# A block pipeline of two turns, and the last odd block added into the even accumulator

## The edit

The second products of a block come two turns after the first ones (four before), and the transposition of h one turn after (two before); the ScalarE copies are moved to match. The loop has two turns less at its end. Blocks 77 and 78, the last two, are both scattered into accumulator 0, each waiting for the scatter just before it, and the load of accumulator 1 waits for the odd scatters up to block 75 alone.

```diff
-            sp.wait_ge(FF["r", "y_ready"], BLK)
-            for k in (1, 0):
-                for i in range(k, YR, 2):
-                    sp.wait_ge(scattered[i], 16 * ((BLK + YR - 1 - i) // YR))
+            for k, upto in ((1, BLK - 2), (0, BLK)):
+                for i in range(YR):
+                    if upto == BLK or i % 2:
+                        sp.wait_ge(scattered[i], 16 * ((upto + YR - 1 - i) // YR))
@@ gpsimd
-                if i >= 2:
-                    pool.wait_ge(scattered[(i - 2) % YR], 16 * ((i - 2) // YR + 1))
+                back = 1 if i >= BLK - 2 else 2
+                if i >= back:
+                    pool.wait_ge(scattered[(i - back) % YR], 16 * ((i - back) // YR + 1))
                 pool.indirect_dma_start(
-                    acc_dram[i % 2], bass.IndirectOffsetOnAxis(...),
+                    acc_dram[i % 2 if i < BLK - 2 else 0], bass.IndirectOffsetOnAxis(...),
@@ run_blocks
-            END = BLK + 4
+            END = BLK + 2
@@ scalar
                 if has(2):
-                    act.wait_ge(FF["r", "hT_ready"], i - 1)
-                    need(act, FF["r", "y_ready"], i - 3)
-                    act.activation(h_r[0:IH, u % 2]..., HT[u % 2][0:IH, 0:2 * P],
+                    act.wait_ge(FF["r", "y_ready"], i - 1)
+                    j = u - 2
+                    need(act, scattered[j % YR], 16 * ((i - 2) // YR if m is None else m + j // YR))
+                    act.activation(y_rows[:, j % YR], YB[u % 2][:, 0:C], ACT.Copy).then_inc(y_staged, 1)
+                if has(1):
+                    act.wait_ge(FF["r", "hT_ready"], i)
+                    need(act, FF["r", "y_ready"], i - 2)
+                    act.activation(h_r[0:IH, (u + 1) % 2]..., HT[(u + 1) % 2][0:IH, 0:2 * P],
                                    ACT.Copy).then_inc(FF["r", "hhi_ready"], 1)
-                if has(4):
-                    act.wait_ge(FF["r", "y_ready"], i - 3)
-                    j = u - 4
-                    need(act, scattered[j % YR], 16 * ((i - 4) // YR if m is None else m + j // YR))
-                    act.activation(y_rows[:, j % YR], YB[u % 2][:, 0:C], ACT.Copy).then_inc(y_staged, 1)
@@ tensor
-                if has(4):
+                if has(2):
                     slot = slots["second"][n]
-                    pe.wait_ge(FF["r", "hhi_ready"], i - 3)
-                    need(pe, y_staged, i - 5)
+                    pe.wait_ge(FF["r", "hhi_ready"], i - 1)
+                    need(pe, y_staged, i - 3)
                     products(YB[u % 2][:, 0:C], ...)
-                if has(2):
-                    pe.wait_ge(FF["r", "h_ready"], i - 1)
-                    need(pe, FF["r", "hhi_ready"], i - 3)
-                    h_turn("r", (u + 2) % 4, HT[u % 2])
+                if has(1):
+                    pe.wait_ge(FF["r", "h_ready"], i)
+                    need(pe, FF["r", "hhi_ready"], i - 2)
+                    h_turn("r", (u + 3) % 4, HT[(u + 1) % 2])
```

More of the change, by code:

```diff
@@ L521, in _ @@
                 pool.wait_ge(y_staged, i + 1)
-                if i >= 2:
-                    pool.wait_ge(scattered[(i - 2) % YR], 16 * ((i - 2) // YR + 1))
+                back = 1 if i >= BLK - 2 else 2
+                if i >= back:
+                    pool.wait_ge(scattered[(i - back) % YR], 16 * ((i - back) // YR + 1))
                 pool.indirect_dma_start(
-                    acc_dram[i % 2], bass.IndirectOffsetOnAxis(ap=row_ids[:, i:i + 1].bitcast(U32), axis=0),
+                    acc_dram[i % 2 if i < BLK - 2 else 0], bass.IndirectOffsetOnAxis(ap=row_ids[:, i:i + 1].bitcast(U32), axis=0),
                     y_rows[:, i % YR, :], None, compute_op=ALU.add).then_inc(scattered[i % YR], 16)
@@ L641, in turn @@
                 if has(2):
-                    act.wait_ge(FF["r", "hT_ready"], i - 1)
-                    need(act, FF["r", "y_ready"], i - 3)
-                    act.activation(h_r[0:IH, u % 2].rearrange("p c t -> p (c t)"), HT[u % 2][0:IH, 0:2 * P],
-                                   ACT.Copy).then_inc(FF["r", "hhi_ready"], 1)
-                if has(4):
-                    act.wait_ge(FF["r", "y_ready"], i - 3)
-                    j = u - 4
-                    need(act, scattered[j % YR], 16 * ((i - 4) // YR if m is None else m + j // YR))
-                    act.activation(y_rows[:, j % YR], YB[u % 2][:, 0:C], ACT.Copy).then_inc(y_staged, 1)
+                    act.wait_ge(FF["r", "y_ready"], i - 1)
[5 more added lines that the diff above has]
+                    need(act, FF["r", "y_ready"], i - 2)
+                    act.activation(h_r[0:IH, (u + 1) % 2].rearrange("p c t -> p (c t)"), HT[(u + 1) % 2][0:IH, 0:2 * P],
+                                   ACT.Copy).then_inc(FF["r", "hhi_ready"], 1)
             run_blocks(act, turn)
@@ L779, in head @@
                 count = UN if m is not None else 1
-                for stage, at in (("first", i), ("second", i - 4)):
+                for stage, at in (("first", i), ("second", i - 2)):
                     if m is None and not 0 <= at < BLK:
```

## The program it belongs to

```python
scores = softmax(xt @ Wg.T)                       # 16 experts
gidx = top_k(group_scores, 2); topi = top_k(masked, 4)
combine = zeros((T, E)).at[arange(T)[:, None], topi].add(weights)
h = silu(einsum('td,eid->eti', xt, W1)) * einsum('td,eid->eti', xt, W3)
expert_out = einsum('eti,edi->etd', h, W2)
y = einsum('etd,te->td', expert_out, combine)
z = silu(xt @ Ws1.T) * (xt @ Ws3.T) @ Ws2.T       # shared experts
return y + z
```

## Where the time went without the edit

| | |
|---|---|
| median of 3 runs | 408.9 us (408.72 to 415.05) |
| the profiled execution | 409.83 us, span 407.8 us, mean granted clock 0.938 |
| PE busy | 310.1 us (76%) |
| POOL busy | 224.2 us (55%) |
| DVE busy | 197.7 us (48%) |
| ACT busy | 160.5 us (39%) |

### Its profile

The page is one execution under the profiler, slowest core; times in us unless marked ns, Lnnn a source line. Parts: engine busy times, 40 slices in busy tenths (PEclk is TensorE's granted clock), DMA queues, the critical chain, the costliest instruction groups (busy, mean ns, idle before and its releaser), DMA issues.

```text
span 407.8 us, 6393 instructions
## 1 busy us (share of the span) xinstructions
PE 310.1 (76%) x1460; PEld 230.2 (56%) x1461; DVE 197.7 (48%) x593; ACT 160.5 (39%) x461; POOL 224.2 (55%) x217
## 2 busy tenths in 40 slices
PE   0311386796795787889999999999999999999000
PEld 0211354484474565667777777777777777776000
DVE  6699999999999558412222222212222222221055
ACT  3623346241331322245544445544555444554000
POOL 4202222277177277762877887786666666667600
PEclk9999998899599799999999999999999999999655
DMA  7997985022023023734768777776766667654598
GB/s 228 307 308 222 304 276 178 27 97 98 11 99 112 0 111 112 219 111 96 132 125 134 134 138 137 129 139 113 116 110 107 106 106 108 107 63 51 55 322 305
DMA packets 41875, 57.65 MB, mean 141 GB/s; under 512 B 4807, under 2 KB 37703, under 8 KB 41167
## 3 DMA queue, kind: packets, MB, share of 16 engines
q1 hardware_dynamic: 24463, 33.78, 29.3%
q0 software_dynamic: 15216, 21.55, 28.7%
q10 hardware_dynamic: 2176, 2.10, 1.5%
HBM read 29.18 MB, written 28.23 MB: 141 GB/s over the span
## 4 chain that ended last, share of the span: by engine, by line
PE 58%; DVE 28%; DMA 6%; issue 3%; ACT 3%; SPq 1%; POOL 0%; DVEq 0%; POOLq 0%; ACTq 0%
PE bank L670 43%; DVE den L951 6%; PE bank L675 5%; PE bank L664 4%; PE bank L724 3%; DMA acc_rows<-y_rows,row_ids 3%; DMA acc_in<-acc_rows 2%; DVE stats L840 2%; DVE bb L932 2%; DVE h L909 1%; DVE den L942 1%; DVE aa L935 1%; DVE num L955 1%; DVE num L947 1%; DVE base L918 1%
## 5 line engine op out<-in xcount | busy, mean ns | idle before, releaser
L524 POOL DMA_INDIRECT acc_rows<-y_rows,row_ids x79 | 123.2, 1559 | 60.6 <-DMA acc_rows<-y_rows,row_ids 21.9
L670 PE MATMUL bank<-w_raw,x_r 128*128 x316 | 106.7, 460 | 0.0
L513 POOL DMA_INDIRECT expert_rows<-rows_x,posi x64 | 64.2, 1002 | 43.4 <-DVE posi L1061 25.2
L1151 DVE COPY row_ids<-g_rows 128x1 int32 (+1 forms) x79 | 12.2, 154 | 151.6 <-ACT h L638 151.6
L670 PE MATMUL bank<-w_raw,h_r 88*128 x316 | 81.5, 380 | 0.1
L670 PEld LDWEIGHTS bank<-w_raw,h_r 88*128 88x128 f32 x316 | 59.7, 190 | 20.7 <-issue 0.5
L670 PEld LDWEIGHTS bank<-w_raw,x_r 128*128 128x128 f32 x316 | 53.8, 190 | 17.0 <-issue 0.3
L670 PE MATMUL bank<-w_raw,s_x 128*128 128x352 f32 x128 | 50.8, 524 | 2.2 <-DVE h L912 2.2
L638 ACT ACTIVATE h<-bank 128x176 f32<-128x176 f32 x79 | 25.1, 318 | 61.5 <-PE bank L670 61.5
L644 ACT ACTIVATE h_r<-bank 88x256 f32<-88x256 f32 x79 | 30.0, 380 | 37.3 <-PE bank L675 37.3
L675 PE MATMUL bank<-ident,h 128*88 128x128 f32 x222 | 42.8, 273 | 0.0
(11 more groups left out here) (153 smaller groups left out, 312.2 us busy)
## 6 DMA issues: line engine op xcount, KB each, us to landing
g_rows<-expert_rows SPq DMA_DIRECT2D x79, 136.5 KB, 2.7
acc_rows<-zero SPq DMA_DIRECT2D x2, 2176.0 KB, 24.6
acc_in<-acc_rows SPq DMA_DIRECT2D x8, 512.0 KB, 8.4
w_raw<-in_w_dram SPq DMA_DIRECT2D x3, 1056.0 KB
w_raw<-in_w_dram SPq DMA_DIRECT2D x1, 2112.0 KB
x_in<-in_x_dram SPq DMA_DIRECT2D x4, 512.0 KB, 8.4
v_in<-in_ctx_dram SPq DMA_DIRECT2D x4, 512.0 KB, 9.8
out_dram<-base ACTq DMA_DIRECT2D x8, 256.0 KB, 3.3
```

The source lines that it names most:

```text
L513: pool.indirect_dma_start(region, bass.IndirectOffsetOnAxis(ap=posi[:, g, at:at + 1].bitcast(U32), axis=0), rows_x[:, g % 2, b], None).the ...
L524: pool.indirect_dma_start(acc_dram[i % 2], bass.IndirectOffsetOnAxis(ap=row_ids[:, i:i + 1].bitcast(U32), axis=0), y_rows[:, i % YR, :], N ...
L670: m = pe.matmul(out_, left(c), right(c), start=(c == 0), stop=(c == 1))
```

## Expected

TensorE was taken to bound the loop, unchanged in time, and the scatters the end. Even loads finishing earlier gave 402.05 - 399.5 = about 2.5 us less, or 406.4 us, range 401.5 to 409.5.

## Timing with the edit

The kernel now needs 7.1% more time.

The changed kernel takes 439.6 us (435.9 to 440.5, median of 6 runs) against 408.8 us: 1.071 times the time before, with a 95% interval of 1.067 to 1.075. It is slower by 30.8 us; 406.4 us had been forecast. Ratios and intervals here are taken from the fast executions alone, so they differ a little from the quotients of the medians. The profiled execution of it took 435.86 us, with a mean granted clock of 0.919 (before 0.938). These lines of its page answer to those of before.

The account below looks back on a forecast made before the run.

Parts of the forecast that it names:

- the pipeline of two turns adds no stall that I can see: Loop: the copy of the transposed h hides under the next turn's x transposition and first products, so no added stall.
- so the loop should take what it took: Loop: TensorE bounds it before and after with the same sum of work, so its time stays unchanged.
- The earlier rows: Kernel's end: block 76's rows come 3.0 us earlier, its scatter follows with the same lag and starts at about 377.4.
- The sum: Ahead of block 76's second product: two x transpositions, two first products, one h transposition less, 2 x (0.22 + 1.19) + 0.22 = 3.0 us.
- The end: Behind the loop: odd load over by 387, four even loads alone until about 400; about 2.5 us less than before.
- a longer chain of scatters: Blocks 76 to 78: two links instead of one, 377.4 + 2 x 4.4 + 4.3 = 390.5, or 391 beside the odd load; 389.1 before.
- the link from the scatter of block 77 to that of block 78: Kernel's end: block 78's scatter waits for block 77's, one of two links of 4.4 us each.
- the way to slower: Kernel's end: the odd load slows the two serial scatters by 3 us each, total 411 us; slower by over 2% 0.03.
- The four even loads: Kernel's end: alone, 4.3 us to the first landing and 1.49 us for each further one, so about 400 with the issues.
- the last landing: Kernel's end: last even load lands at about 400, entered as 399.5 against 402.05 before, about 2.5 us less.
- the 4.3 us to the first landing: Even loads at the end: time to first landing, estimated from the odd load's start and the row of the third add.

## Looking back

### Why the prediction was wrong

**The main cause.** The kernel became slower by 30.8 us because TensorE's register loads of expert numbers, two loads of eight at the head of each round of eight turns, are no longer hidden. TensorE stands for about 2.1 us at each of eight heads (17.15 us in the profiled execution), and works at a lower clock in the turn behind six of them (10.3 us). That the loads are the cause is shown by three runs of the changed kernel. With the same numbers loaded one by one, two in every turn, it took 410.5 us, without the stops. With TensorE's loop written out and the loads left in groups of eight the stops stayed, at 1.46 us. With the loads taken out of the loop and the branch left, so that later rounds used the numbers of the first, the stops behind the branch went (410.8 us).

Two things came together at a head. By the rows of one head in each kernel, the work that covers TensorE's instruction stream there lasts 2.0 us and not 4.1, because the last copy that the stream waits for is a later one. And the load for the second products takes 2.2 us where it took 0.6, which these loads of the two kernels show (ns of the shorter, the median and the longer):

```profile
L784 PEldq TENSOR_LOAD <-table x2: 591/759/927, 292.2 to 293.3; - x2
L785 PEldq TENSOR_LOAD <-table x2: 599/1416/2234, 289.3 to 290.0; - x2
```

Each alone would have cost about a quarter of a stop, by an estimate from these two heads. In the kernel before, the loads were done 1.4 us before the next transposition started, of which the changed kernel needs 0.3 (292.2 to 292.5), so a load longer by 1.6 us would have stood out by some 0.5 us. In the changed kernel, a load of 0.6 us would have left 2.18 - 1.6 = about 0.6 us. No run changed one of the two without the other, so their shares are not shown.

Why the load got longer is not shown either. What it does differently is where it begins: two entries ahead of the round's first block, as a pipeline of two turns needs it, in place of four (a line of the change that the diff does not show). All of TensorE's loads of eight that begin at the round's first block or four entries ahead of it took 0.59 to 0.94 us. Those that begin two entries ahead took 1.9 to 2.5 us, with and without a branch, inside the loop and ahead of it, and one of ten from there 2.6. In the kernel before, VectorE's load of eight, which begins one entry ahead, already took 1.9 to 2.3 us:

```profile
L1140 DVEq TENSOR_LOAD <-table x7: 1853/2065/2332, 213.2 to 332.7; - x7
```

The step that failed is "the pipeline of two turns adds no stall that I can see", and with it "so the loop should take what it took": the loop took 27.5 us more in stops and slow turns. The step had been taken from the data: when is the copied h there, and when do the second products want it? That was right: no product waits for it inside the loop. What was not asked is what the instruction stream itself has to do between two products, and how much queued work that needs. No stop in the profile before hinted at it, but the code shows the loads of `head`, once a round, and the trace before has the time of each.

The Trainium skill, Perfetto Trace Analysis, section Sequencer Loop, says that an engine's sequencer pushes engine instructions into a queue and executes control instructions itself. This trace agrees: the stops have no releaser, and in the one shown the second load runs from 290.0 to 292.2 while the queued work ends at 290.3. The Trainium skill, Runtime: NRT & Kernel Launch, section on instruction fetch mechanics, gives about 200 ns for each register loaded, for loads that the runtime makes from HBM, and warns of the stall behind a taken branch whose target lies outside the window of instructions on hand. Here, with loads from SBUF, the measurements differ by load: about 0.27 us a register for the loads that begin two entries ahead, 0.07 us for those of 0.59 us, and 0.3 us for a load of one register. No stop was seen behind the branch alone.

**The earlier rows.** It was said that block 76, the third from the end, would come out of the second products 3.0 us earlier and its scatter follow with the same lag. The scatter started as forecast, and by luck. With the loads taken to the turns and so no stops, it started at 377.2 us (377.4 forecast, 380.5 before), but the copy of block 76 ended at 376.3 us and not earlier than before (375.2). The sum counted the x transpositions and first products of two later blocks as saved; for the last blocks there are no such later blocks. What changed was the lag behind the copy: 5.3 us in the execution that the forecast had read, 3.0 us in two others with four turns, and 0.9 us here. With four turns and only the end of the change, the scatter of block 76 started at 377.1 us too. This kernel took 411.5 us and the one with the loads taken to the turns 410.5, and their intervals against before overlap: no gain of the shorter pipeline of the size forecast was seen.

**The end.** Adding the last odd block into the even accumulator and loading the odd one early was forecast to win 2.5 us behind a longer chain of scatters. Put alone into the kernel before it lost 2.6 us. The mis-sized term is the link from the scatter of block 77 to that of block 78, at 4.4 us: it took 7.6 us, because under the odd load the scatter of block 77 took 6.9 us. The load was forecast to slow two scatters by 3 us each only as the way to slower; it slowed one by that much, and the serial order handed it on to block 78. The four even loads were sized about right: 8.5 us from the last scatter's landing were forecast, and it was 8.4 in the changed kernel and 9.4 with the end alone. Three small slips in the forecast's sums don't change this: its terms give the last landing at 399.8 us and not 399.5, two scatters slowed by 3 us each give 412.4 us and not 411, and the 4.3 us to the first landing come from the first add behind the odd load (at 390.64 us), not from the third.

What stays open is why a load of eight takes 0.6 us from one place of the table and 2.2 us from another, and how much of the loss the shorter pipeline would have made with a short load.

### What to carry to other kernels

When the depth of a software pipeline is cut, count the slack of the instruction streams as well as that of the data: at the last wait ahead of a loop head, the work already queued must cover everything that the sequencer does there, register loads above all. Read the time of these loads from the trace rather than from their number of registers, and again after a change that moves where they begin. Spread such loads over the turns, or keep the depth. And when an experiment adds instructions, count them in its trace before reading its time. A transfer started under the last links of a serial chain may cost the chain as much as it hides.

### What was not expected of the hardware

- A load of eight registers from SBUF on TensorE took 0.59 us in the median of 14 in the kernel before, and 2.1 to 2.5 us in the changed kernel where it begins two entries ahead of the round's first block; one of ten from there took 2.6 us.
- With no branch near it, such a pair of loads held TensorE for 1.46 us beyond the queued work on average, and for 2.14 us with the loop's branch and arithmetic.
- In the changed kernel six stops of 2.05 to 2.41 us were followed by a slow turn (granted clock 0.67 over the one looked at), and those of 1.76 and 2.14 us were not (2.10 us for the eight products). With the loop written out one stop of 1.56 us was followed by a slow turn, and seven others of 1.16 to 1.68 us were not.
- A scatter with an add of 128 rows took 3.5 to 4.2 us (block 76) and, right behind it, 6.9 to 7.8 us (block 77) beside a load of 2 MB from the other accumulator.
